# GpSimd finishes each head group's outputs alone, and SyncE issues every bulk transfer

## The diff under test

GpSimd multiplies the fourth head three times, for 32 partitions each, straight into the place where its outputs belong, and no transfer moves it. GpSimd rounds the group's outputs itself, right behind the multiplications, and takes the rest. The output products of groups 0 to 5 stand one position earlier, and with them most loads of their weights. The last output product and the last transpose use bank 6 in place of bank 7. All loads and stores that ScalarE issued are issued by SyncE at the same positions, behind its small transfers of that position.

```diff
-WO_AT = [PERIOD * n + 14 - (n == GROUPS - 2) - 5 * (n == GROUPS - 1) for n in range(GROUPS)]
+WO_AT = [PERIOD * n + 13 - 4 * (n == GROUPS - 1) for n in range(GROUPS)]
-ITEMS += [(35, 1, "x2", 0), (36, 1, "x2", 1), (53, 1, "x2", 2), (53, 2, "x2", 3)]
+ITEMS += [(33, 1, "x2", 0), (36, 1, "x2", 1), (53, 1, "x2", 2), (53, 2, "x2", 3)]
+ITEM_BANK = [6 if item[2:] in (("wo", BR * GROUPS - 1), ("x2", RT - 1)) else 7 for item in ITEMS]
-COPY_AT, NORM_AT, MOVE_AT, SPLIT_AT = LATE = tuple(KC - 1 + LAG + i for i in (0, 3, 4, 5))
+COPY_AT, NORM_AT = LATE = tuple(KC - 1 + LAG + i for i in (0, 3))
...
-            def move_last_head(n):
-                sp.wait_ge(o_normed, normed_to(n))
-                for c in range(OC):
-                    sp.dma_start(oP[HD:P, c, :], o3[bass.ts(c, P - HD), :]).then_inc(o3_moved, 16)
...
-                n = at_block(k, MOVE_AT)
-                if n is not None and n % 2:
-                    move_last_head(n)
+                for i in range(MT):
+                    if k == DONE_AT[i] + 2:
+                        store_chunk(sp, i)
+                        if i + HELD < MT:
+                            load_codes(sp, i + HELD)
+                    if k == DONE_AT[i] + 4 and i + 2 < MT:
+                        load_scales(sp, i + 2)
+                for q in range(WQ_RING + 2, NQ):
+                    if k == Q_AT.get(q - WQ_RING, -1) + 1:
+                        load_wq(sp, q)
+                for n in range(GROUPS):
+                    if k == WO_LOAD[n]:
+                        load_wo(sp, n)
+                for m in range(MT):
+                    if k == WF_LOAD[m]:
+                        load_wf(sp, m)
...
-            def round_output(n):
-
-                act.wait_ge(o3_moved, 16 * OC * (n + 1))
-                if n >= 2:
-                    act.wait_ge(item_done, ITEM["wo", BR * (n - 2) + BR - 1] + 1)
-                act.copy(oT[:, n % 2, 0], oP[:, :, :]).then_inc(o_hi, 1)
...
-                    pool.tensor_tensor(oP[0:HD, 2, :], o[:, 0, :], r[:, 0, :], ALU.mult).then_inc(o_normed, 1)
-                    if group:
-                        pool.wait_ge(o3_moved, 16 * OC * group)
-                    pool.tensor_tensor(o3[:, :], o[:, 1, :], r[:, 1, :], ALU.mult).then_inc(o_normed, 1)
-
-            def rest_of_output(n):
+                    pool.tensor_tensor(oP[0:HD, 2, :], o[:, 0, :], r[:, 0, :], ALU.mult).then_inc(o_pieces, 1)
+                    for c in range(OC):
+                        rows = bass.ts(c, P - HD)
+                        pool.wait_ge(o_pieces, OC * group + c + 1)
+                        ins = pool.tensor_tensor(oP[HD:P, c, :], o[rows, 1, :], r[rows, 1, :], ALU.mult)
+                        ins.then_inc(o_normed if c == OC - 1 else o_pieces, 1)
+
+            def split_output(n):
+
+                pool.wait_ge(o_normed, 2 * (n + 1))
+                pool.wait_ge(o_pieces, OC * (n + 1))
+                if n >= 2:
+                    pool.wait_ge(item_done, ITEM["wo", BR * (n - 2) + BR - 1] + 1)
+                pool.tensor_copy(oT[:, n % 2, 0], oP[:, :, :]).then_inc(o_hi, 1)
                 pool.wait_ge(o_hi, n + 1)
                 pool.tensor_tensor(oT[:, n % 2, 1], oP[:, :, :], f32(oT[:, n % 2, 0]), ALU.subtract).then_inc(o_lo, 1)
...
                 n = at_block(k, NORM_AT)
                 if n is not None:
                     normalize_output(n)
-                    if n == BLOCKS - 1:
-                        rest_of_output(n // 2)
+                    if n % 2:
+                        split_output(n // 2)
```

More of the change, by code:

```diff
@@ L97 @@
 MAX_AT = {0: (0, 1), 1: (2, 3), 2: ()}
-COPY_AT, NORM_AT, MOVE_AT, SPLIT_AT = LATE = tuple(KC - 1 + LAG + i for i in (0, 3, 4, 5))
-CLOSE = dict(zip(LATE, (NCH, NCH + 2, NCH + 2, NCH + 2)))
+COPY_AT, NORM_AT = LATE = tuple(KC - 1 + LAG + i for i in (0, 3))
+CLOSE = dict(zip(LATE, (NCH, NCH + 2)))
 WQ_HI, WQ_LO = [[max(Q_AT[q] - lead, 0) if q in Q_AT else None for q in range(NQ)] for lead in (4, 3)]
@@ L208, in flamingo_block @@
         rB = sb(att, "rB", [HD, 2, 512], F32)
-        o3 = sb(att, "o3", [HD, SEQ], F32)
         oP = sb(att, "oP", [P, OC, SEQ], F32)
@@ L238, in flamingo_block @@
             [sem(f"{n}{i}") for i in range(2)] for n in ("code_at", "scale_at", "w_stored", "row_in", "sums_out", "rB_in")]
-        o3_moved, out_done = sem("o3_moved"), sem("out_done")
+        out_done = sem("out_done")
         ident_done, ones_done = sem("ident_done"), sem("ones_done")
@@ L250, in flamingo_block @@
         pv_done, o_copied, rden_done, o_normed = sem("pv_done"), sem("o_copied"), sem("rden_done"), sem("o_normed")
+        o_pieces = sem("o_pieces")
         bent, w_ready = sem("bent"), sem("w_ready")
@@ L309, in down_bank @@
             return r + 2 if r < BR else r - BR
-        def normed_to(n):
-            return n // 2 * 3 + (3 if n % 2 else 1)
         def load_wq(on, q):
@@ L491, in items @@
                     if (at, s) == (k, slot):
-                        if n:
-                            pe.wait_ge(item_out, n)
-                        else:
-                            bank_free(7, NU)
-                        fill(kind, i, bank[:, 7, :]).then_inc(item_done, 1)
+                        before = [m for m in range(n) if ITEM_BANK[m] == ITEM_BANK[n]]
+                        if before:
+                            pe.wait_ge(item_out, before[-1] + 1)
+                        elif ITEM_BANK[n] == 7:
+                            bank_free(7, NU)
+                        else:
+                            pe.wait_ge(o_copied, BLOCKS)
+                        fill(kind, i, bank[:, ITEM_BANK[n], :]).then_inc(item_done, 1)
             def leading_scores(n, t):
@@ L697, in _ @@
                                    ).then_inc(sg_done, 1)
[L698 to L713, removed]
                 for q in range(OC + 1, NQ):
@@ L719, in _ @@
                         round_wo(n)
-                n = at_block(k, SPLIT_AT)
-                if n is not None and n % 2:
-                    round_output(n // 2)
                 for m in range(MT):
@@ L781, in items @@
                         dve.wait_ge(item_done, n + 1)
+                        o = bank[:, ITEM_BANK[n], :]
                         if kind == "wo":
@@ L786, in items @@
                                 dve.wait_ge(tanh_done, 1)
-                            dve.scalar_tensor_tensor(out=xres[:, r, :], in0=bank[:, 7, :], scalar=gate_tanh[:, 0:1],
+                            dve.scalar_tensor_tensor(out=xres[:, r, :], in0=o, scalar=gate_tanh[:, 0:1],
                                                      in1=xres[:, r, :], op0=ALU.mult, op1=ALU.add
@@ L793, in items @@
                         else:
-                            for src, dst in places(kind, i, bank[:, 7, :]):
+                            for src, dst in places(kind, i, o):
                                 ins = dve.tensor_copy(dst[0], src)
@@ L797, in items @@
                             dve.wait_ge(item_hi, sum(item[2] != "wo" for item in ITEMS[:n + 1]))
-                            take_out(kind, i, bank[:, 7, :]).then_inc(item_out, 1)
+                            take_out(kind, i, o).then_inc(item_out, 1)
             def maximum(n, t):
@@ L811, in copy_output @@
                 if n >= 2:
-                    dve.wait_ge(o_normed, normed_to(n - 2))
+                    dve.wait_ge(o_normed, n - 1)
                 dve.tensor_copy(oS[:, n % 2, :], bank[0:HD + 1, 6, :]).then_inc(o_copied, 1)
@@ L959, in _ @@
                         rest_of_wo(n)
-                n = at_block(k, SPLIT_AT)
-                if n is not None and n % 2 and k < NCH + 2:
-                    rest_of_output(n // 2)
                 n = at_block(k, NORM_AT)
```

## The program it belongs to

```python
def _L0_xattn_ref(latents, context, Wq, Wk, Wv, Wo):   # B=2, 256 rows each, D=512, 512 context rows
    H, KV, HD = (16, 4, 96); G = H // KV
    hidden = concatenate([context, latents], axis=1)
    q, k, v = latents @ Wq.T, hidden @ Wk.T, hidden @ Wv.T      # heads split off and transposed
    scores = einsum('bkgqd,bksd->bkgqs', q, k) / sqrt(HD)
    attn = softmax(scores, axis=-1)
    out = einsum('bkgqs,bksd->bkgqd', attn, v)                   # back to (b, q_len, H * HD)
    return out @ Wo.T
def _L0_ffn_ref(x, ...):                                         # 4-bit weights, M=1792
    Wg, Wu, Wd = dequant_nf4(gate), dequant_nf4(up), dequant_nf4(down)
    return (silu(x @ Wg.T) * (x @ Wu.T)) @ Wd.T
x = x + tanh(g_xattn[0]) * _L0_xattn_ref(layernorm(x), ctx_4096, Wq, Wk, Wv, Wo)
x = x + tanh(g_ffn[0]) * _L0_ffn_ref(layernorm(x), ...)
```

## Where the time went without the edit

| what | value |
|---|---|
| median time (lowest to highest of 3) | 477.89 us (474.31 to 479.96) |
| profiled execution, its span | 475.98 us, 474.2 us |
| PE, DVE, ACT, POOL busy | 91%, 61%, 62%, 33% |
| mean granted TensorE clock | 0.971; 6 tenths in the slice from 332 to 344 us |
| transfers by queue, share of 16 engines | q10 51.91 MB, 33.5%; q1 14.49 MB, 10.3% |
| bulk issues by ACT | 14 stores, 14 expanded weights, 12 codes, 24 scales, 7 wo, 18 wq |

### One profiled run, no edit

One profiled execution on the slowest core, in us unless ns is written; L12 is line 12 of the kernel. 1 busy time (PEld: TensorE's weight loads), 2 busy tenths in 40 slices (PEclk: granted clock), 3 DMA queues, 4 the chain that ended last, 5 costly groups with the idle time before them and its releaser, 6 DMA issues.

```text
span 474.2 us, 5336 instructions
## 1 busy us (share of the span) xinstructions
PE 431.8 (91%) x2008; PEld 337.9 (71%) x2008; DVE 289.7 (61%) x393; ACT 293.3 (62%) x287; POOL 155.2 (33%) x94
## 2 busy tenths in 40 slices
PE   4999888998999979998997999699399799999997
PEld 4999787674767747765765775467288699888875
DVE  3887556576785755777578677537178626352423
ACT  4356888887777586796775768596543378613010
POOL 5021024509353175192464512461453011300000
PEclk9999999999999999999899899989689899999999
DMA  8960006655355442567545246429600347330102
GB/s 277 303 174 20 26 2 242 196 171 175 95 202 149 172 121 85 180 185 276 135 150 152 71 141 198 141 59 371 193 8 1 133 135 267 132 136 19 47 1 88
DMA packets 21338, 66.74 MB, mean 141 GB/s; under 512 B 5168, under 2 KB 5936, under 8 KB 21312
## 3 DMA queue, kind: packets, MB, share of 16 engines
q10 hardware_dynamic: 11424, 51.91, 33.5%
q1 hardware_dynamic: 9888, 14.49, 10.3%
HBM read 53.48 MB, written 12.09 MB: 138 GB/s over the span
## 4 chain that ended last, share of the span: by engine, by line
PE 65%; DVE 14%; DMA 9%; ACT 5%; POOL 3%; issue 2%; SPq 2%
PE bank L436 14%; PE bank L438 14%; PE bank L437 14%; PE bank L545 11%; DVE oS L817 4%; DMA oP<-o 4%; PE bank L511 3%; PE bank L531 3%; DMA qT_hi<-negmax 3%; PE bank L527 3%; PE bank L528 3%; ACT code_in L665 2%; DVE negmax L805 2%; POOL wo L943 1%; DMA softmax_sums<-oS 1%
## 5 line engine op out<-in xcount | busy, mean ns | idle before, releaser
L665 ACT ACTIVATE code_in<-code_in 128x1536 f32<-128x1536 f32 (+1 forms) x112 | 165.8, 1484 | 6.0 <-issue 4.4
L545 PE MATMUL bank<-prob,v 128*97 128x512 f32 x192 | 90.3, 594 | 0.0
L913 POOL TENSOR_TENSOR scale_in<-code_in,scale_in 128x1536 f32<-128x1536 f32 x14 | 50.1, 3580 | 112.4 <-ACT code_in L665 112.4
L805 DVE TENSOR_REDUCE negmax<-bank 128x1 fp32r<-128x768 f32 x64 | 61.1, 955 | 37.8 <-PE bank L511 37.4
L690 ACT ACTIVATE prob<-bank 128x1024 f32<-128x1024 f32 x48 | 48.9, 1018 | 38.2 <-PE bank L531 38.1
L436 PE MATMUL bank<-xT_hi,wf 128*128 128x256 f32 (+1 forms) x160 | 53.4, 334 | 0.9 <-DVE wf L775 0.9
L817 DVE RECIPROCAL oS<-oS 1x512 f32<-1x512 f32 x16 | 53.6, 3349 | 0.5
L438 PE MATMUL bank<-xT_hi,wf 128*128 128x256 f32 (+1 forms) x160 | 52.9, 331 | 0.0
L437 PE MATMUL bank<-xT_lo,wf 128*128 128x256 f32 (+1 forms) x160 | 52.8, 330 | 0.0
L511 PEld LDWEIGHTS bank<-kT_hi,qT_hi 96*128 96x128 f32 x128 | 37.0, 312 | 19.8 <-DVE negmax L805 10.4
L511 PE MATMUL bank<-kT_hi,qT_hi 96*128 96x512 f32 (+1 forms) x128 | 46.0, 441 | 5.2 <-DVE negmax L805 4.5
(11 more groups left out here) (102 smaller groups left out, 865.0 us busy)
## 6 DMA issues: line engine op xcount, KB each, us to landing
ffn_weights<-scale_in ACTq DMA_DIRECT2D x14, 768.0 KB, 4.0
wf_raw<-ffn_weights ACTq DMA_DIRECT2D x14, 768.0 KB, 5.1
code_in<-in_codes ACTq DMA_DIRECT2D x12, 768.0 KB, 5.7
scale_in<-in_absmax ACTq DMA_DIRECT2D x24, 384.0 KB, 4.8
wo_raw<-in_wo_t ACTq DMA_DIRECT2D x7, 768.0 KB, 4.3
wq_raw<-in_wq_t ACTq DMA_DIRECT2D x18, 256.0 KB, 4.6
rB<-softmax_sums SPq DMA_DIRECT2D x16, 192.0 KB, 2.9
ctx_raw<-in_ctx_t SPq DMA_DIRECT2D x8, 256.0 KB, 8.1
```

Source lines behind the costliest of these rows:

```text
L545: mm = pe.matmul(bank[0:HD + 1, 6, :], v[b][:, t, g, :], prob[:, k % RING, a, :], start=t == 0, stop=t == KT - 1)
L665: act.activation(src.bitcast(F32), src if j == 0 else src.bitcast(F32), ACT.Prelu, bias=bias, scale=scale, alpha=alpha).then_inc(bent, 1)
L805: dve.tensor_reduce(negmax[:, n % 2, t:t + 1], bank[:, 4:6, :].rearrange("p a n -> p (a n)")[:, 0:KEYS], AX.X, ALU.max, negate=True).then_ ...
L913: pool.tensor_tensor(scale_in[:, i % 2, :], code_in[:, i % HELD, :].bitcast(F32), scale_in[:, i % 2, :], ALU.mult).then_inc(w_ready, 1)
```

## On the chip

Faster: a run takes 3.0% less time than it did.

| | before | after |
|---|---|---|
| median of the runs beside each other | 476.1 us (472.72 to 479.96) | 461.04 us (459.06 to 462.09) |
| ratio, 95% interval | | 0.9702 (0.962 to 0.9783) |
| profiled execution, its span | 475.98 us, 474.2 us | 459.06 us, 457.0 us |
| PE, DVE, ACT, POOL busy | 91%, 61%, 62%, 33% | 93%, 64%, 62%, 38% |
| mean granted TensorE clock | 0.971 | 0.989 |

The account below looks back on a forecast made before the run. TensorE, 91% busy, was taken to bound the kernel. Waits of 8.2 and about 4.5 us plus about 2.5 us of slower products gave 15 us, less 3 us: from 477.89 us to 466 us, range 457 to 476 us.

Parts of the forecast that it names:

- The main cause: Behind TensorE's 8.2 us wait: the fourth head's transfer, for whose landing ScalarE sat 7.18 us before rounding; the change removes it.
- The longest wait: Where the feed-forward part has begun, TensorE's output product waits 8.2 us for a group's rest from GpSimd; all expected gone.
- the lower clock: After the long wait, products took 0.63 us, later 0.39 us; some twelve instructions were to give about 2.5 us back.
- TensorE's two waits for the rest of output weights: 6.5 us together, the weights standing behind GpSimd's wait for ScalarE; about 4.5 us expected back.
- GpSimd's extra work: Three products, at most 754 ns each, and a rounding of at most about 1.83 us: about 3.3 us more per group.
- The price: 3 us set against the gain: bulk transfers share SyncE's queue and order with the small rows of maxima.
- the way to the other side: TensorE waits 1.5 us more at each of 16 rows of maxima, 24 us against 15: about 487 us; slower by over 1%, 0.11.

## Afterwards

### Why the prediction held in sum, and where its terms were off

The forecast was 466 us in a range of 457 to 476 us, faster with 0.73; measured were 461.04 us, ratio 0.9702 (0.962 to 0.9783). Direction and range held, but that the sum came near is in part luck: its terms were off in both directions.

**The main cause was named rightly.** It is the transfer that carried every fourth head to its free partitions. SyncE issued it in three pieces of 32 KB, behind the round trip of the next block's reciprocals, and a piece landed 1.8 to 7.3 us after its issue (median 3.0 us). Everything that finishes a group stood behind the landing, and TensorE behind that. The chain of waits in the trace before shows it for one group (start us, us, what): the transfer, ScalarE's rounding, GpSimd's rest of the outputs, its rest of the output weights, and only then the product.

```profile
161.36 6.72 DMA oP<-o
168.11 0.84 ACT oT L649
169.02 1.82 POOL oT L933
170.84 3.40 POOL wo L943
174.33 0.47 PE bank L436
```

With the transfer alone taken out, three GpSimd products in its place and all else as before, the kernel took 457.69 us, 0.9628 (0.9605 to 0.9651) of the time before. With the transfer kept and only the wait and the rounding moved from ScalarE to GpSimd it took 476.57 us, 1.0011 (0.9984 to 1.0039). The size of the pieces fits the Trainium skill, "DMA: Bandwidth & Descriptors", section "Rules for kernel authors": under 64 KB a transfer is mostly overhead. The trace agrees: 32 KB landed in a median 3.0 us, the 768 KB of output weights in 4.3 us.

**The longest wait.** I counted the 8.2 us in which TensorE waited for a group's rest, and 2.5 us for the products at the lower clock behind it, 10.7 us. The wait is gone, and the same product takes 0.39 us instead of 0.63 us. But between the first and the third activation of the feed-forward part only 7.6 us were won (20.2 to 12.6 us): TensorE's idle time there fell from 8.2 to 2.4 us, not to nothing. What remains is new: a load of feed-forward weights, issued at 320.01 us behind SyncE's last reciprocals, landed 6.44 us later, and TensorE waited 2.4 us for what is made of it.

**The attention part, mis-sized.** From TensorE's two waits for the rest of output weights, 6.5 us, I expected 4.5 us back and set 3 us against it, 1.5 us in all up to the feed-forward part. The measured gain there is 8.3 us: TensorE's idle time fell from 17.8 to 11.7 us, its busy time from 238.2 to 236.5 us, and the part began 0.5 us sooner. Of the idle time, the two waits came back whole, and a transpose for which TensorE had waited 3.0 us no longer waits, a term that I had put at nothing though the change moves a transpose. Against them stand some 5 us of new or longer waits: for VectorE's maxima, for an exponential, and for VectorE to take output products out of their bank.

The other step that missed is the lower clock. I counted it behind the longest wait alone and put it at nothing in the attention part. Behind the two waits for output weights TensorE's products of this shape also took 0.63 us, at a granted clock of 0.66 (174.3 to 178 us) and 0.73 (307.6 to 314 us). With the transfer alone taken out the same products took 0.39 or 0.40 us; the first activation of the feed-forward part came 11.7 us sooner, of which 4.7 us are idle time and 7.0 us the same number of products at a granted clock of 1.00 instead of 0.97. About 3 of these 7.0 us lie behind the two waits, an estimate from eight products at 0.2 us each behind either. Others lie where TensorE stopped for other reasons (the granted clock was 0.76 from 225 to 232 us and 0.50 from 260.8 to 264.2 us), and why the clock stayed full there with the transfer taken out isn't shown.

ScalarE's own list in the trace before has a wait that looks like a larger cost:

```profile
ACT oT L649 <- DMA oP<-o: 26.3, 6, 7.2
```

It isn't the cost by itself. With this wait and the rounding given to GpSimd nothing was won: GpSimd then stood 65.3 us behind the same landings, with the rests and the output weights behind it.

**GpSimd's extra work.** I set at most 754 ns for each small product and 1.83 us for the rounding, 3.3 us more for a group. The products took 789 ns, the rounding 824 ns, so 2.4 us more (three products and a rounding less the 754 ns of the one product before). GpSimd rose from 33% to 38% busy and bounds nothing.

**The price, in the wrong place.** The 3 us were for rows of maxima delayed by bulk transfers on one queue. Their waits went down, from 4.6 to 3.5 us, and the way to the other side, 1.5 us at each of 16 rows, didn't come. The price came in SyncE's order instead: a load of query weights stood behind a row of maxima for which SyncE waited 11.8 us, and the fourth exponential came 11.8 us after the third instead of 4.8 us, 6.2 us later than before. At the 19th exponential the kernel was still 3.3 us late. With ScalarE issuing as before and the rest of the change in place, the last exponential came 4.5 us sooner than in the changed kernel, in that kernel's fastest execution. SyncE's issuing alone, on the kernel before, took 484.01 us, 1.0142 (1.0075 to 1.0209).

**What the forecast had no term for.** The position of the loads decides whether SyncE can issue them. With products, transposes and bank at their old positions, and the rest of the change in place, the kernel took 476.74 us, and all was lost: SyncE reached the output weights' loads behind the reciprocals, ScalarE waited 25.1 us for them, and TensorE 11.7 us at once behind their rest. Moving only these loads one position earlier brought 466.6 us. So "output products a position sooner" is for the greater part not about the products but about six loads that slip ahead of SyncE's waits. On who issues (in these kernels SyncE and ScalarE alone), the Trainium skill says in "DMA: Bandwidth & Descriptors", section "Issuing engines are not separate DMA queues", that transfers of all issuers run on the same 16 engines, and that several issuers only save the time to initiate them. The trace agrees on the engines: the transfers took 43.8% of their time from two queues before and 44.8% from one after. What the choice cost here is the issuer's order of waits: 8 us by the medians, with the same bytes.

**What stays open.** Whether the change would be faster with ScalarE still issuing can't be told: that kernel scattered from 455.7 to 466.7 us. With the transfer alone taken out and nothing else changed, the ratio is 0.9628 (0.9605 to 0.9651), with the whole change 0.9702 (0.962 to 0.9783): no run shows that GpSimd's rounding, the new positions and SyncE's issuing add anything to it.

### What to carry to other kernels

When a transfer only moves data between partitions of one core, follow everything that stands in order behind its landing, engine by engine, to the places where the bottleneck waits, and count there the wait and also the slower products behind it; then try to write the data in place. Handing the wait to an idler engine doesn't help where that engine also has work that the bottleneck needs. Before giving all issues to one engine, go through its order: each load must stand ahead of the semaphore waits that come later than its data is needed.

### What the runs showed of the hardware

- A GpSimd product of 32 partitions by 256 took 789 ns (732 ns with the transfer alone taken out), that of 96 by 256 took 740 to 867 ns: fewer partitions saved nothing, and three small products cost three times one.
- GpSimd's rounding of 128x768 took 824 ns, as ScalarE's did (834 ns), while its subtraction of the same shape took 1834 ns; I had bounded the rounding by the subtraction.
- The small rows of maxima landed in a median 1.9 us with all bulk transfers on their queue, and in 2.3 us before, while the loads of output weights went from 4.3 to 7.8 us.
- Behind TensorE's waits of 3.0, 3.5 and 8.2 us some products of 128x512 took 0.63 us and not 0.39 us; from 340.3 to 346 us the granted clock was 0.50, the lower of its two levels (1.2 GHz). The length of a stop alone doesn't tell: a transpose waited 2.96 us in the kernel before and also with the transfer taken out, and behind it the clock was 0.50 (260.8 to 264.2 us) in the one and 1.00 (254.2 to 258 us) in the other.
